# Edge-ordered rows in the first attention: stores by SyncE and a gather in the node pass, instead of scatters into a filled node table

## The diff under test

The attention pass no longer scatters. SyncE stores the 512 rows of each chunk in edge order into `sums[0]`, with one DMA. The node pass takes the path of the later ones: ScalarE fills the buffer with `bs`, SyncE loads indices in place of `delta`, and GpSimd gathers `sums[0]` by index. The table `delta` and its filling during the sort are gone.

```diff
@@ sort_edges
-                    FILLING = 2 * NG // SLOTS * SLOTS
-                    rounds(sp, FILLING, SLOTS, tile_and_fill)
-                    for g in range(FILLING // 2, NG):
-                        fill(g)
-                    fill(NG, TAIL, 1)
-                    rounds(sp, NT - FILLING, SLOTS, lambda t, u, turn: tile(t + FILLING, u, turn))
-                    sp.wait_ge(s_filled, 16 * (NG + 1))
+                    rounds(sp, NT, SLOTS, tile)
@@ dot_pass, gpsimd
-                def scatter(c, u, turn):
-                    pool.wait_ge(put_in[u].sem, put_in[u].at(turn))
-                    pool.wait_ge(divided.sem, divided.at(c))
-                    pool.sem_inc(beat, 1)
-                    for t in range(TPC):
-                        pool.indirect_dma_start(
-                            out=out, out_offset=bass.IndirectOffsetOnAxis(ap=put[u][:, t:t + 1], axis=0),
-                            in_=res[u][:, t, :], in_offset=None, bounds_check=last, oob_is_err=False
-                        ).then_inc(sent[u].sem, 16)
-
-                chunks(pool, SL, (0, gather), (-6, scatter))
-                for u in range(SL):
-                    pool.wait_ge(sent[u].sem, sent[u].at((NCH - 1 - u) // SL))
+                rounds(pool, NCH, SL, gather)
@@ dot_pass, sync
-                def load_put(c, u, turn):
-                    if later(turn):
-                        sp.wait_ge(sent[u].sem, sent[u].at(turn - 1))
-                    sp.dma_start(put[u][:], k.meta["dst"][:, bass.ds(c, 1), PUT:PUT + TPC].rearrange("p a w -> p (a w)")
-                                 ).then_inc(put_in[u].sem, 16)
+                def store(c, u, turn):
+                    sp.wait_ge(divided.sem, divided.at(c))
+                    sp.dma_start(out[bass.ds(c * CH, CH), :].rearrange("(t p) f -> p t f", p=P), res[u][:]
+                                 ).then_inc(sent[u].sem, 16)
-                written_out(SL, (0, load), (-4, spread_heads), (-6, load_put))
+                written_out(SL, (0, load), (-4, spread_heads), (-7, store))
+                for u in range(SL):
+                    sp.wait_ge(sent[u].sem, sent[u].at((NCH - 1 - u) // SL))
@@ node_pass, scalar
                 if kind == "attention":
-                    pipeline(act, SL, (1, copy_turned), (-1, norm_rows), (0, root))
+                    pipeline(act, SL, (AHEAD, partial(fill, engine=act)), (1, copy_turned), (-1, norm_rows), (0, root))
@@ node_pass, vector
-                elif dense is not None:
+                elif norm:
                     pipeline(dve, SL, (-1, reciprocals), (0, add), (-1, shifts), (0, statistics), (0, aggregate))
@@ graph_layers
-                sort_edges(nc, top, k, delta, w["bs"])
+                sort_edges(nc, top, k)
-            dot_pass(nc, top, k, "att0", 8, x, delta, 32 ** -0.5)
+            dot_pass(nc, top, k, "att0", 8, x, sums[0], 32 ** -0.5)
-            node_pass(nc, top, k, "node0", "attention", x, end["dst"], sums[0], k.row["bs"], nodes[0], matrix=k.w["Ws"],
-                      dense=delta)
+            node_pass(nc, top, k, "node0", "attention", x, end["dst"], sums[0], k.row["bs"], nodes[0], matrix=k.w["Ws"])
```

More of the change, by code:

```diff
@@ L184, in _, with sort_edges @@
                     ins.then_inc(s_turned, 1)
-def sort_edges(nc, top, k, filled_table, fill_with):
+def sort_edges(nc, top, k):
     KEYS = ("dst", "src")
@@ L222, in sort_edges @@
         ones_row = sb("ones_row", [1, HI], F32)
-        fill_rows = sb("fill_rows", [P, G, C], F32)
-        s_fill_in, s_filled = nc.alloc_semaphore("fill_in"), nc.alloc_semaphore("filled")
         s_mk = [nc.alloc_semaphore(f"sort_const{n}") for n in range(3)]
@@ L263, in sort_edges @@
             with nc.Block() as block:
[L264 to L268, removed]
                 @block.scalar
@@ L1056, in dot_pass @@
     HPP = heads // H
-    IDX_S, IDX_D, PUT = k.META_AT["other"], k.META_AT["key"], k.META_AT["put"]
+    IDX_S, IDX_D = k.META_AT["other"], k.META_AT["key"]
     with ExitStack() as ctx:
@@ L1066, in ps @@
             return ctx.enter_context(nc.psum_tensor(f"{name}_{n}", shape, F32))
-        meta, reset, put = sb("meta", [P, META], I32), sb("reset", [heads, CH]), sb("put", [P, TPC], I32)
+        meta, reset = sb("meta", [P, META], I32), sb("reset", [heads, CH])
         src_rows, dst_rows = sb("src_rows", [P, TPC, C]), sb("dst_rows", [P, TPC, C])
@@ L1086, in dot_pass @@
         loaded = [T(f"loaded{u}", 32, 0) for u in range(SL)]
-        put_in = [T(f"put_in{u}", 16, 0) for u in range(SL)]
         got_src = [T(f"got_src{u}", 16 * TPC, 0) for u in range(SL)]
@@ L1091, in dot_pass @@
         aside = [T(f"aside{u}", 16, 0) for u in range(SL)]
-        sent = [T(f"sent{u}", 16 * TPC, 0) for u in range(SL)]
+        sent = [T(f"sent{u}", 16, 0) for u in range(SL)]
         turned, in_T = T("turned", 2), T("in_T", 2)
@@ L2382, in graph_layers @@
     k.expo = [nc.dram_tensor(f"expo{n}", (8, 2, CH), F32, kind="Internal").ap() for n in range(2)]
-    delta = nc.dram_tensor("delta", (N, C), F32, kind="Internal").ap()
     sums = [nc.dram_tensor(f"sums{n}", (EP, C), F32, kind="Internal").ap() for n in range(7)]
```

## The computation

```python
def _L0_gnn_ref(x, edge_index, Wq, bq, Wk, bk, Wv, bv, Ws, bs):
    q = (x @ Wq + bq).reshape(n, H, C)            # H, C = 8, 32
    k = (x @ Wk + bk).reshape(n, H, C)
    v = (x @ Wv + bv).reshape(n, H, C)
    src, dst = (edge_index[0], edge_index[1])
    alpha = jnp.einsum('ehc,ehc->eh', q[dst], k[src]) / jnp.sqrt(jnp.float32(C))
    amax = jax.ops.segment_max(alpha, dst, num_segments=n)
    ex = jnp.exp(alpha - amax[dst])
    denom = jax.ops.segment_sum(ex, dst, num_segments=n)
    attn = ex / denom[dst]
    msg = (v[src] * attn[:, :, None]).reshape(-1, H * C)
    out = jax.ops.segment_sum(msg, dst, num_segments=n)
    return out + x @ Ws + bs

x = _layernorm(x + _L0_gnn_ref(x, edge_index, ...), axis=-1)
```

## Baseline

| What | Value |
|---|---|
| time, median of 3 runs | 5850.76 us (5850.21 to 5865.62) |
| the profiled execution, its time and its span | 5866.89 us, 5865.2 us |
| busy share of the span: PE, DVE, ACT, POOL | 77%, 75%, 53%, 59% |
| DMA packets, bytes | 605,684, 1217.38 MB |
| scatters into `delta`, first and last start | 865.0 us, 1637.5 us |
| filling of `delta`, first and last issue | 179.5 us, 529.5 us |
| node pass of the attention: first load, store of the last full group | 1648.2 us, 2087.8 us |
| last node pass (`node3`): first bias fill, last gather | 4889.7 us, 5406.2 us |

### One profiled run, no edit

How to read it: one execution, slowest core, us unless ns; L and a number is a source line. 1 busy time by engine, 2 the same in 40 slices (tenths; PEclk the granted TensorE clock), 3 DMA queues, 4 the chain that set the end, 5 groups by cost and what they waited for, 6 DMA issues and landing times. The chain is left out here.

```text
span 5865.2 us, 87500 instructions
## 1 busy us (share of the span) xinstructions
PE 4544.7 (77%) x20630; PEld 3027.7 (52%) x20630; DVE 4405.7 (75%) x10655; ACT 3091.2 (53%) x6197; POOL 3441.0 (59%) x3345
## 2 busy tenths in 40 slices
PE   7899969999979978667844777577777488887665
PEld 2455534444468867556744323233334377776555
DVE  8899947666657744794466999799988576767999
ACT  7688823333347733222300788657666334554777
POOL 0577747777710057676676777577777576776000
PEclk9999979999989989668977998899888799999787
DMA  0575255555579967676777899766555476665998
GB/s 9 157 190 142 44 132 154 152 153 146 150 273 362 365 206 227 191 226 194 217 206 219 289 325 319 252 174 168 157 156 151 134 226 211 225 220 195 341 344 302
DMA packets 605684, 1217.38 MB, mean 208 GB/s; under 512 B 177844, under 2 KB 399942, under 8 KB 605540
## 3 DMA queue, kind: packets, MB, share of 16 engines
q1 hardware_dynamic: 272020, 523.89, 30.2%
q0 software_dynamic: 153568, 313.14, 19.4%
q10 hardware_dynamic: 179952, 378.73, 17.5%
HBM read 804.63 MB, written 483.60 MB: 220 GB/s over the span
## 5 line engine op out<-in xcount | busy, mean ns | idle before, releaser
L1553 POOL DMA_INDIRECT node_g<-sums,node_idx x782 | 786.9, 1006 | 299.8 <-issue 238.7
L951 DVE TENSOR_TENSOR_SCAN hyp_acc<-hyp_keep,hyp_acc,hyp_turn 128x512 f32<-128x512 bf16 x392 | 480.0, 1266 | 380.7 <-PE hyp_turn L907 374.2
L888 POOL DMA_INDIRECT hyp_rows<-sums,hyp_meta x588 | 591.3, 1006 | 247.7 <-issue 167.3
L907 PE MATMUL hyp_turn<-ident,hyp_rows 128*128 128x128 f32 x1568 | 277.1, 334 | 296.6 <-DMA hyp_rows<-sums,hyp_meta 235.6
L888 POOL DMA_INDIRECT hyp_rows<-nodes,hyp_meta x196 | 197.2, 1006 | 522.8 <-DMA hyp_keep<-keep_dst 466.2
L1582 PE MATMUL node_y<-wT_W_root,node_x_T 128*128 128x256 f32 x1564 | 361.9, 389 | 67.5 <-DVE node_res L1731 59.4
L907 PEld LDWEIGHTS hyp_turn<-ident,hyp_rows 128*128 128x128 f32 x1568 | 223.5, 172 | 357.6 <-DMA hyp_rows<-sums,hyp_meta 237.7
L1027 ACT ACTIVATE hyp_res<-hyp_row,hyp_meta 128x256 f32<-128x256 f32 x392 | 164.3, 470 | 391.0 <-PE hyp_row L920 391.0
L1731 DVE TENSOR_TENSOR node_res<-node_y,node_g 128x512 f32<-128x512 f32 x359 | 231.4, 684 | 181.0 <-DMA node_g<-sums,node_idx 144.1
L920 PE MATMUL hyp_row<-w_W,hyp_acc 128*128 128x256 f32 x1568 | 361.9, 385 | 0.0
L1582 PEld LDWEIGHTS node_y<-wT_W_root,node_x_T 128*128 128x128 f32 x1564 | 297.5, 194 | 119.1 <-DVE node_res L1731 69.8
(11 more groups left out here) (423 smaller groups left out, 13231.2 us busy)
## 6 DMA issues: line engine op xcount, KB each, us to landing
sums<-hyp_res ACTq DMA_DIRECT2D x196, 512.0 KB
nodes<-node_res ACTq DMA_DIRECT2D x130, 768.0 KB, 4.4
node_x<-nodes SPq DMA_DIRECT2D x130, 768.0 KB
att_spread<-expo SPq DMA_DIRECT2D x392, 128.0 KB
gat_spread<-expo SPq DMA_DIRECT2D x196, 256.0 KB, 5.1
delta<-fill_rows SPq DMA_DIRECT2D x65, 768.0 KB
node_x<-in_x_dram SPq DMA_DIRECT2D x65, 768.0 KB
node_g<-delta SPq DMA_DIRECT2D x65, 768.0 KB
```

The costliest lines, as they stand in the source:

```text
L888: pool.indirect_dma_start(out=rows[u][:, t, :], out_offset=None, in_=table, in_offset=bass.IndirectOffsetOnAxis(ap=meta[u][:, IDX + t:IDX ...
L907: ins = pe.transpose(turn_ps[u % WB][:, h, t * P:(t + 1) * P], rows[u][:, t, h * P:(h + 1) * P], k.ident[:])
L951: dve.tensor_tensor_scan(acc[u][:, h, :], keep[u][:], turn_ps[u % WB][:, h, :], acc[(u - 1) % SL][:, h, CH - 1:CH], ALU.mult, ALU.add).the ...
L1553: pool.indirect_dma_start(out=g_in[u][0:parts, j, :], out_offset=None, in_=sums, in_offset=bass.IndirectOffsetOnAxis(ap=idx[u][0:parts, j: ...
```

## Forecast, written ahead of the run

GpSimd's indirect DMAs were taken to bound the later attention pass before and the node pass after, with TensorE limiting the freed attention pass. Terms -60 - 2 - 3 + 82 = +17 us gave 5868 us, between 5846 and 5888.

## Measured

Run time stayed within half a per cent, up by 0.33%.

| What | Before | After |
|---|---|---|
| median of 8 runs | 5857.61 us | 5874.72 us |
| lowest and highest | 5850.21 to 5865.62 us | 5872.60 to 5880.82 us |
| ratio to before, 95% interval | | 1.0033 (1.0024 to 1.0043) |
| profiled execution, its span | 5865.2 us | 5877.1 us |
| HBM read, written | 804.63, 483.60 MB | 803.94, 432.40 MB |

The kernel became slower by 17 us, 0.33%, although it moves 77 MB less. The small difference is what two large ones leave. The table cuts both traces (one profiled execution each) at the first load of each stage. A few us in a long stretch can be chance: the unchanged code of the last row took 3760.5 to 3770.3 us in the seven traces of this case.

What follows compares the result with a forecast made beforehand.

Steps and rivals of the forecast that it cites:

- The node pass: First node pass, now gathering by index: 391 indirect DMAs at 1.31 us plus 16 us, 528 us against some 446, +82 us.
- The attention pass's pace: Attention pass without scatters: TensorE becomes the limit again, about 33 chunks save 1.8 us each, -60 us.
- the early window: Early attention chunks, said to need no scatters yet: TensorE busy 198.95 of 200 us, 13 chunks at 15.4 us.
- The end of the attention pass: End of the attention pass: the last store replaces a queue of eight scatters, -2 us.
- The filling: Filling of the table beside the sort: removing it is worth some -3 us.
- VectorE alone bounds the ranking: Sort beside the filling: VectorE bounds it, 3.72 instructions per us with the filling, 3.76 without.
- The sum: Whole kernel: -60 - 2 - 3 + 82 = +17 us, so 5868 us.

## Looking back

### Why the prediction came out

**The main cause.** The kernel became slower by 17 us (5857.6 to 5874.7 us, ratio 1.0033, 1.0024 to 1.0043) because the node pass, now gathering by index, is bound by GpSimd's 391 indirect DMAs, one every 1.31 us, and takes 84 us longer (449.0 to 532.8 us), while the attention pass, freed of its 196 scatters, gives back only 64 to 71 us. Each half was run alone: the new attention pass in the old kernel took 5789.5 us against 5853.6 us, the new node pass in the old kernel 5937.4 us against the same 5853.6 us.

**The node pass, forecast at +82 us.** It was worked out from the last node pass of the old kernel, which gathers in the same way: 391 issues of 1.31 us are 512 us, and 16 us at the ends. Measured, +83.8 us: 449.0 to 532.8 us, of which 512.0 us lie between the start of the first gather and the end of the last, and 20.8 us at the ends. The mechanism holds. When the gathers were issued but their index bound let them fetch next to nothing, the time stayed at 5874.6 us (5874.7 us with the rows) and each still held GpSimd for 1006 ns. When one of six was left out, the stage took 463.1 us, 70 us less, and TensorE became the limit again (busy for 297.5 of 300 us).

The Trainium skill, on the page "DMA: Bandwidth & Descriptors", section "SWDGE vs HWDGE vs iDMA", states that the descriptors of GpSimd's transfers, the orders that the DMA engines carry out, are computed by software on that engine, and those of SyncE and ScalarE by hardware. The traces agree as far as they show it: a gather costs GpSimd 1006 ns with or without bytes, and with SyncE's stores of 512 rows, 0.42 us of issue each, in the attention pass TensorE was still busy for 599.69 of 600 us.

**The attention pass's pace, forecast at -60 us.** The forecast took 15.4 us per chunk from the early part of the stage, where TensorE was saturated, against 17.2 us in the later part, where GpSimd was. Measured, 15.4 us per chunk from 900 to 1500 us, and -58.2 us from the first load to the last division (849.2 to 791.0 us). Another execution of the old attention code took 842.2 us for it, and against that it is -51 us. It is the number of issues that counts, not the scattering: with the source rows gathered twice and nothing scattered, GpSimd had twelve issues per chunk again at 1.42 us, a chunk took 17.0 us, and the kernel 5956.3 us.

One reading behind this term was wrong. The prediction took the early window, 850 to 1050 us, for one in which no scatters are needed yet. The first scatter starts at 865.0 us, and 44 of the 138 indirect DMAs of that window are scatters (kernel before, 850 to 1050 us):

```profile
L1133 POOL DMA_INDIRECT delta<-att_res,att_put x44 | 50.3, 1144 | 16.5 <-issue 12.5 <-DMA att_put<-meta_dst 4.0
```

GpSimd was falling behind there already: it gathered the rows of 94/8 = 11.75 chunks while VectorE did 13. Its gathers had a lead, as 56 of them, for seven chunks, were issued before the first scatter. That this lead kept TensorE busy fits the counts and was not tested. The 15.4 us are TensorE's pace all the same, and the changed kernel has it.

**The end of the attention pass, forecast at -2 us.** This is the term that was mis-sized. It counted only the scatters still queued behind the last division against one store. Measured, -12.6 us: 17.6 us from the last division to the next stage's first load became 5.0 us. Of the 17.6 us, 9.7 us passed after GpSimd was through with the last scatter. That wait was left out of the forecast. The changed stage, which ends with SyncE's store, goes on 4.3 us after its issue (1569.7 to 1574.0 us).

**The filling, forecast at -3 us.** Measured, -3.8 us: the last ranked record was stored at 733.6 us before and 729.8 us after. In the runs that keep the filling it was 733.5 and 733.6 us, in three others without it 730.5, 730.9 and 731.3 us. Filling 50,000 rows beside the ranking had been nearly free, so its removal gained little, though it took 51 MB of writes away. That VectorE alone bounds the ranking, as the prediction has it, is not shown: from 200 to 525 us TensorE was busy for 305.69 us and VectorE for 302.99 us.

**The sum, forecast at +17 us and 5868 us.** The difference between the medians is +17.1 us. The absolute time lies 7 us above the forecast, because the kernel before, at 5850.8 us when the forecast was made, came to 5857.6 us over eight runs. The two traces differ by only 11.9 us, since the profiled execution of the old kernel, 5866.9 us, was a long one: its attention stage took 866.8 us, and the same code 859.7 us in the run where only the node pass was changed. Against that execution the attention's gain is -64 us, -51 us of pace and -12.5 us at the end, and -64 us is also what the new attention pass measured alone. The forecast had -62 us, from -60 and -2. So the sum came out this close partly by luck: a pace gain put up to 9 us too high stood against an end put some 10 us too low.

### What to carry to other kernels

Count the indirect DMAs of each stage and multiply by the time between issues, here 1.3 to 1.4 us, before looking at bytes: what matters is on which side of the stage's limit that product falls. Taking 196 scatters out of one stage paid 51 to 58 us of pace, because GpSimd was its limit, and 12.6 us at its end; putting 391 gathers into a stage that had none cost 84 us because there they became the limit. The attention's half alone leaves its rows out of the node sums, so to keep its gain the rows would have to get there without as many indirect DMAs; that was not tried.

### What the runs showed of the hardware

In the node pass an indirect DMA holds GpSimd for the same 1006 ns whether it fetches rows or skips nearly all of them (305 issues in 400 us with next to nothing fetched, 307 with rows), and 0.3 us pass between two of them.

In the attention pass the same gathers are slower: 1082 ns on average for the source rows and 1064 ns for the destination rows of the changed kernel, 1190 and 1115 ns with twelve issues per chunk, against 1006 ns in the node pass. Most of them are not: over the whole stage of the changed kernel the median is 1006 ns and the longest 1957 ns, so some long ones make the mean. The Trainium skill, page "SBUF — State Buffer", section "Who interferes with whom", states that VectorE and GpSimd share a pair of ports and that an instruction of one can hold the other up. The longer gathers would fit that; no run here isolates it.

Stages that end with indirect writes leave late. After the last scatter of the attention pass had left GpSimd (1638.5 us) the next load came 9.7 us later (9.6 us in the run where only the node pass was changed). Two other stages of the kernel before end with scatters, and the next instructions follow 7.9 us (734.6 to 742.5 us) and 12.2 us (4597.8 to 4610.0 us) after them. In the changed attention pass the next load came 4.3 us after SyncE's last store had been issued. The run with twelve gathers and SyncE's stores also went on 4.3 us after its last store (1653.1 to 1657.4 us). What fills the longer time was not isolated.
